# Values calls of two key tiles, one transpose of the row maxima and a longer loop body for TensorE, in a fused attention and feed-forward kernel

**Trace summary.** How to read it: one execution, slowest core, us unless ns; L and a number is a source line. 1 busy time by engine, 2 the same in 40 slices (tenths; PEclk the granted TensorE clock), 3 DMA queues, 4 the chain that set the end, 5 groups by cost and what they waited for, 6 DMA issues and landing times.

```text
span 1812.5 us, 33440 instructions
## 1 busy us (share of the span) xinstructions
PE 1700.6 (94%) x9704; PEld 1117.6 (62%) x9704; DVE 1274.2 (70%) x2422; ACT 1141.0 (63%) x2122; POOL 1395.0 (77%) x903
## 2 busy tenths in 40 slices
PE   5677999999999999999999999999999999999986
PEld 4343666666666666666666666666666666666654
DVE  4655777776777777677777767777776777777744
ACT  1345676666676666666666666666666676666653
POOL 0246888887898788789878878987887898688883
PEclk9789999999999999999999999999999999999999
DMA  4544455445445544544554454455445445445300
GB/s 107 94 93 93 94 118 91 100 100 108 104 100 112 98 98 95 108 106 99 111 96 100 96 107 105 97 114 95 101 96 108 104 99 112 88 98 105 71 25 24
DMA packets 114068, 175.20 MB, mean 97 GB/s; under 512 B 16704, under 2 KB 51136, under 8 KB 113856
## 3 DMA queue, kind: packets, MB, share of 16 engines
q1 hardware_dynamic: 113856, 172.62, 45.6%
HBM read 53.02 MB, written 16.78 MB: 39 GB/s over the span
## 4 chain that ended last, share of the span: by engine, by line
PE 84%; DMA 5%; issue 4%; DVE 3%; POOL 3%; ACT 2%; SPq 0%; ACTq 0%; POOLq 0%; DVEq 0%
PE ps_f L696 17%; PE ps_st L621 14%; PE ps_s L599 13%; PE ps_pv L636 13%; PE ps_f L710 10%; DMA g_stack<-c_rows 5%; PE ps_m L667 3%; PE ps_m L647 3%; PE ps_m L566 2%; PE ps_m L678 2%; PE ps_m L609 2%; PE ps_m L657 1%; POOL hid_lo L446 1%; PE ps_m L586 1%; PE ps_m L587 1%
## 5 line engine op out<-in xcount | busy, mean ns | idle before, releaser
L1003 DVE TENSOR_REDUCE row_neg<-ps_s 128x1 f32<-128x512 f32 x1024 | 687.5, 679 | 281.4 <-PE ps_s L599 274.8
L821 ACT ACTIVATE probs<-ps_st 128x512 f32<-128x512 f32 x1024 | 599.1, 597 | 281.1 <-PE ps_st L621 232.4
L416 POOL TENSOR_TENSOR tile_sum<-tile_sum,probs 128x1024 f32<-128x1024 f32 x256 | 607.1, 2388 | 8.6 <-ACT probs L821 8.6
L621 PE MATMUL ps_st<-g_stack,k_stack 100*128 100x512 f32 x1024 | 454.7, 445 | 24.3 <-issue 23.9
L599 PE MATMUL ps_s<-k_stack,g_stack 98*128 98x512 f32 x1024 | 421.1, 412 | 43.2 <-issue 17.3
L696 PE MATMUL ps_f<-x_t,gu_hi 128*128 128x512 f32 x1536 | 424.0, 399 | 6.3 <-DVE tanh_g L1050 3.7
L412 POOL TENSOR_TENSOR tile_sum<-probs 128x1024 f32<-128x1024 f32 x128 | 303.3, 2391 | 102.4 <-ACT probs L821 72.9
L696 PEld LDWEIGHTS ps_f<-x_t,gu_hi 128*128 128x128 f32 x1536 | 287.2, 189 | 79.0 <-DVE tanh_g L1050 6.6
L621 PEld LDWEIGHTS ps_st<-g_stack,k_stack 100*128 100x128 f32 x1024 | 196.5, 192 | 220.6 <-issue 134.2
L636 PE MATMUL ps_pv<-probs,x_v 128*32 128x512 f32 x2048 | 277.0, 613 | 0.0
L446 POOL TENSOR_TENSOR hid_lo<-hid,hid_hi 128x512 fp32r<-128x512 f32 x192 | 245.9, 1287 | 15.6 <-ACT hid_hi L862 15.1
(11 more groups left out here) (113 smaller groups left out, 1712.4 us busy)
## 6 DMA issues: line engine op xcount, KB each, us to landing
k_stack<-xt SPq DMA_DIRECT2D x256, 128.0 KB, 2.5
g_stack<-gt_hi SPq DMA_DIRECT2D x128, 256.0 KB
x_a<-in_L_attn_x SPq DMA_DIRECT2D x32, 512.0 KB, 5.8
k_stack<-xt SPq DMA_DIRECT2D x256, 64.0 KB, 2.1
g_stack<-gt_lo SPq DMA_DIRECT2D x64, 256.0 KB
x_v<-in_L_attn_x SPq DMA_DIRECT2D x64, 256.0 KB, 4.3
x_r<-in_L_attn_x SPq DMA_DIRECT2D x32, 512.0 KB, 5.1
out_x<-x SPq DMA_DIRECT2D x32, 512.0 KB, 2.6
```

Source lines behind the costliest of these rows:

```text
L416: nc.gpsimd.tensor_tensor(total, total, probs[:, here % RING, heads, :], ALU.add).then_inc(add_done, 1)
L621: mm(ps_st[:, j % 2, :], k_stack[0:ROWS, slot, k * P:(k + 1) * P], g_stack[0:ROWS, slot, :], start=True, stop=True).then_inc(st_ready, 1)
L821: nc.scalar.activation(probs[:, here % RING, j, :], ps_st[:, j % 2, :], ACT.Exp).then_inc(exp_done, 1)
L1003: v.tensor_reduce(row_neg[:, g, q, j:j + 1], ps_s[:, q % 2, :], AX.X, ALU.max, negate=True).then_inc(max_done, 1)
```

**Timings so far.**

- time, median of 3 (lowest to highest): 1816.13 us (1814.16 to 1819.2)
- profiled execution: its own time, its span: 1814.32 us, 1812.5 us
- TensorE busy (matmul): 1700.6 us, 94%
- GpSimd busy: 1395.0 us, 77%
- VectorE busy: 1274.2 us, 70%
- ScalarE busy: 1141.0 us, 63%
- mean granted clock of TensorE: 0.98
- DMA engines, mean busy share: 45.6%

**Reference program.**

```python
q, k, v = (_lowrank(xh, U, V, b) for ...)        # xh = x as (b, 512, 8 heads, 32)
scores = jnp.einsum('bqhd,bkhd->bhqk', q, k) / DH ** 0.5
attn = jax.nn.softmax(scores, axis=-1)
out = jnp.einsum('bhqk,bkhd->bqhd', attn, v)
x = _layernorm(x + out)
h = jax.nn.silu(x @ wg.T) * (x @ wu.T)           # hidden 768
x = _layernorm(x + h @ wd.T)
```

**Modification.**

`values` is called for two key tiles at once: key tiles 0 and 1 in a block of number 3 modulo 4 (lag 11), tiles 2 and 3 in a block of number 1 modulo 4 (lag 13), ahead of the sums of the probabilities. Before, it was called in every block, for one tile. `probs` holds four key tiles in place of three, and the waits on it are counted anew. The copy of the attention to SBUF moves one block later and behind the fourth exponential, ahead of the copy of `c_rows`. The row maxima are kept as (head, tile) in one row of 16, so one transpose replaces four, and the two copies and two DMAs behind it work on 16 partitions of 128 elements in place of 4 of 512. TensorE's program has eight peeled batches and a loop of four trips with six batches each; the other engines keep their loops of three batches.

```diff
-LAG_PV = 9
+LAG_PV = (11, 13)
+LAG_V = 6
...
+    PE_PEEL = 4 + (NB - 4) % (2 * RING)
+    PE_TRIPS = (NB - PE_PEEL) // (2 * RING)
...
-        probs = sb("probs", [P, RING, GH, SEQ])
+        probs = sb("probs", [P, T, GH, SEQ])
...
-        neg_hi = sb("neg_hi", [GH, SEQ], F32R)
-        neg_lo = sb("neg_lo", [GH, SEQ], F32R)
+        neg_hi = sb("neg_hi", [GH * T, P], F32R)
+        neg_lo = sb("neg_lo", [GH * T, P], F32R)
...
-        row_neg = sb("row_neg", [P, NG, T, GH])
+        row_neg = sb("row_neg", [P, NG, GH, T])
...
-                wait(sp, pv_done, (b.u(g) - 1) * T)
+                wait(sp, pv_done, (b.u(g) - 1) * 2)
...
-                        if b := at(s, i, LAG_PV - 3):
-                            load_v(b, (i - LAG_PV + 3) % BLOCKS // 4)
+                        if b := at(s, i, LAG_V):
+                            load_v(b, (i - LAG_V) % BLOCKS // 4)
...
-                for t in range(T):
-                    last = nc.tensor.transpose(ps_m[0:GH, 0, t * P:(t + 1) * P], row_neg[:, g, t, :], ident[:])
-                last.then_inc(negt_ready, 1)
+                nc.tensor.transpose(ps_m[0:GH * T, 0, 0:P], row_neg[:, g, :, :].rearrange("p j t -> p (j t)"),
+                                    ident[:]).then_inc(negt_ready, 1)
...
-            def values(s, i):
-                b, v = at(s, i, LAG_PV), (i - LAG_PV) % BLOCKS
-                if not b:
-                    return
-                g, k = v // 4, v % 4
-                here = (2 * b.r + g) * 4 + k
-                pe.wait_ge(exp_done, b.u(g) * (GH * T) + (k + 1) * GH)
-                if k == 0:
+            def values(s, i, pair):
+
+                b = at(s, i, LAG_PV[pair])
+                if not b:
+                    return
+                g = (i - LAG_PV[pair]) % BLOCKS // 4
+                pe.wait_ge(exp_done, b.u(g) * (GH * T) + (2 * pair + 2) * GH)
+                if pair == 0:
                     pe.wait_ge(xv_loaded[g], b.n * 16 + 16)
                     wait(pe, attn_copied, b.u(g))
-                for j in range(GH):
-                    h = g * GH + j
-                    last = mm(ps_pv[BLK * j:BLK * (j + 1), 0, :], x_v[:, k, h * DH:(h + 1) * DH],
-                              probs[:, here % RING, j, :], start=(k == 0), stop=(k == T - 1))
+                for k in (2 * pair, 2 * pair + 1):
+                    for j in range(GH):
+                        h = g * GH + j
+                        last = mm(ps_pv[BLK * j:BLK * (j + 1), 0, :], x_v[:, k, h * DH:(h + 1) * DH],
+                                  probs[:, k, j, :], start=(k == 0), stop=(k == T - 1))
                 last.then_inc(pv_done, 1)
...
-                    values(s, i)
+                    if i % 4 == 3:
+                        values(s, i, 0)
                     if i % 4 == 1:
+                        values(s, i, 1)
                         prob_sums(s, i)
...
-                for s in range(2, PEEL):
+                for s in range(2, PE_PEEL):
                     blocks(Step(s), general)
-                with pe.Fori(0, TRIPS) as trip:
-                    for c in range(RING):
-                        blocks(Step(PEEL + c, trip), general)
+                with pe.Fori(0, PE_TRIPS) as trip:
+                    rings = trip * 2
+                    for c in range(2 * RING):
+                        blocks(Step(PE_PEEL + c, rings), general)
...
-                    nc.scalar.copy(neg_hi[:], ps_m[0:GH, 0, :]).then_inc(neghi_done, 1)
+                    nc.scalar.copy(neg_hi[:], ps_m[0:GH * T, 0, 0:P]).then_inc(neghi_done, 1)
...
                 if j == 0:
-                    wait(act, pv_done, u * T + k - 2)
+                    wait(act, pv_done, (u - 1) * 2 + k // 2 + 1)
                 if j % 2 == 0:
-                    wait(act, add_done, u * (2 * (T - 1)) + (2 * k - 2 * (T - 1) if k < 3 else 0) + j // 2 + 1)
-                nc.scalar.activation(probs[:, here % RING, j, :], ps_st[:, j % 2, :], ACT.Exp).then_inc(exp_done, 1)
+                    wait(act, add_done, (u - 1) * (2 * (T - 1)) + 2 * (max(k, 1) - 1) + j // 2 + 1)
+                nc.scalar.activation(probs[:, k, j, :], ps_st[:, j % 2, :], ACT.Exp).then_inc(exp_done, 1)
...
-                    if i % 4 == 0:
+                    exps(s, i, 3)
+                    if i % 4 == 1:
                         copy_attention(s, i)
-                    exps(s, i, 3)
                     if i % 4 == 1:
                         copy_c(s, i)
...
-                    v.tensor_reduce(row_neg[:, g, q, j:j + 1], ps_s[:, q % 2, :], AX.X, ALU.max,
+                    v.tensor_reduce(row_neg[:, g, j, q:q + 1], ps_s[:, q % 2, :], AX.X, ALU.max,
                                     negate=True).then_inc(max_done, 1)
...
-                    v.tensor_tensor(neg_lo[:], ps_m[0:GH, 0, :], neg_hi[:].bitcast(F32), ALU.subtract).then_inc(neglo_done, 1)
+                    v.tensor_tensor(neg_lo[:], ps_m[0:GH * T, 0, 0:P], neg_hi[:].bitcast(F32), ALU.subtract).then_inc(neglo_done, 1)
```

More of the change, by code:

```diff
@@ L150, in build @@
         mid_sb = small("mid_sb", [BLK, H, DH + 1])
-        assert at_byte <= RING * GH * tile_bytes
+        assert at_byte <= T * GH * tile_bytes
         k_stack = sb("k_stack", [P, RING * GH, SEQ], F32R)
@@ L411, in add_tiles @@
                     wait(pool, sum_ready, u)
-                    nc.gpsimd.tensor_tensor(total, probs[:, (here - 1) % RING, heads, :], probs[:, here % RING, heads, :],
+                    nc.gpsimd.tensor_tensor(total, probs[:, 0, heads, :], probs[:, 1, heads, :],
                                             ALU.add).then_inc(add_done, 1)
@@ L415, in add_tiles @@
                     pool.wait_ge(add_done, u * (2 * (T - 1)) + 2 * (k - 2) + pair + 1)
-                    nc.gpsimd.tensor_tensor(total, total, probs[:, here % RING, heads, :],
+                    nc.gpsimd.tensor_tensor(total, total, probs[:, k, heads, :],
                                             ALU.add).then_inc(add_done, 1)
@@ L814, in exps @@
                 u = b.u(g)
-                here = (2 * b.r + g) * 4 + k
                 act.wait_ge(st_ready, u * (GH * T) + k * GH + j + 1)
                 if j == 0:
-                    wait(act, pv_done, u * T + k - 2)
+                    wait(act, pv_done, (u - 1) * 2 + k // 2 + 1)
                 if j % 2 == 0:
-                    wait(act, add_done, u * (2 * (T - 1)) + (2 * k - 2 * (T - 1) if k < 3 else 0) + j // 2 + 1)
-                nc.scalar.activation(probs[:, here % RING, j, :], ps_st[:, j % 2, :], ACT.Exp).then_inc(exp_done, 1)
+                    wait(act, add_done, (u - 1) * (2 * (T - 1)) + 2 * (max(k, 1) - 1) + j // 2 + 1)
+                nc.scalar.activation(probs[:, k, j, :], ps_st[:, j % 2, :], ACT.Exp).then_inc(exp_done, 1)
             def copy_attention(s, i):
-                if b := at(s, i, LAG_PV + 3):
-                    g = (i - LAG_PV - 3) % BLOCKS // 4
-                    act.wait_ge(pv_done, b.u(g) * T + T)
+                if b := at(s, i, LAG_PV[1]):
+                    g = (i - LAG_PV[1]) % BLOCKS // 4
+                    act.wait_ge(pv_done, b.u(g) * 2 + 2)
                     wait(act, proj_ready, b.u(g) - 1)
```

**Forecast.** TensorE, busy 94% of the span, was taken as the bound. Savings of 38, 15 and 14 us, together 67 (1749 us), less 20 to 25 us given back, led to a forecast of 1770 us, range 1746 to 1798.

**Effect.**

| | before | changed |
|---|---|---|
| median (lowest to highest), us | 1817.66 (1814.16 to 1822.0) | 1837.89 (1831.17 to 1839.5) |
| profiled execution: time, span, us | 1814.32, 1812.5 | 1839.17, 1837.4 |
| TensorE busy, us | 1700.6 | 1675.8 |

A forecast was written before the change was run, and what follows sets the result against it.

The forecast's parts named there:

- what leaves TensorE's stream counts nearly in full: Across TensorE's own stream: it stands idle almost only in 21.8 us of gaps and 7.6 us before the scores.
- What comes back: Blocks 0 and 2 modulo 4, losing some 1.1 us of values work each: 20 to 25 us given back as waiting.
- The c_rows part: Scores waiting for the c_rows DMA after a shortened block: about 0.4 us a batch, 12 us given back.
- The part of ScalarE and VectorE: ScalarE and VectorE lag where blocks are short: as much again as for c_rows, 12 us given back.
- The reason given for the c_rows part: c_rows transfer queues behind those of gt, which start before the longer block, so only part of 1.1 us becomes waiting.
- strongest way to the other side: Full c_rows latency costs both units 1.1 us (70 us), short blocks 10: about 1829 us; slower by over 0.3%: 0.06.
- Entries into the 32-column form: Values calls and sums: a unit keeps two of four entries, 0.3 us each over 64 units, 38 us saved.
- One transpose of the maxima: On the chain, four transposes take 0.44 us, one about 0.2; 0.23 us over 64 units, 15 us saved.
- The longer loop: TensorE's loop goes back three times in place of eight: five returns of 2.7 us, 14 us saved.

**Why the prediction was wrong.**

**The main cause.** The change is three changes, and they were told apart. With all of it but the pairing of the values calls the kernel takes 1780.67 us (0.9803 of before); with the pairing added it takes 1837.89 (1.0104). The pairing costs 55 us, because a values call, 1.1 us of TensorE's work, stood in places where TensorE would otherwise have had to wait for other engines. There it cost little or nothing. Moved into the next block, it costs 0.86 us in the new place, and in the old one a wait comes in for it, wholly or in part. Between these two kernels a batch grew from 51.15 to 52.67 us: 3.42 us came into blocks 1, 3, 5 and 7, 4.35 us (four calls of 1.09) left the other four blocks, 2.8 us of them came back as waiting, and the way from block 7 to block 0 got 0.4 us shorter. That makes some 43 of the 55 us; 11 more lie at the returns of TensorE's loop.

Block 0 shows it best. TensorE transposes x into its one miscellaneous PSUM bank (`ps_m`), ScalarE copies it, VectorE takes the rest, and only then may the transposes of x1 write the same bank. The timeline of the kernel before:

```profile
855.17 0.60 PE L566 MATMUL ps_m<-ident,x_a 128*128 128x128 f32 x4
855.81 0.59 ACT L788 CAST xt<-ps_m 128x512 fp32r<-128x512 f32 x1
856.17 1.06 PE L636 MATMUL ps_pv<-probs,x_v 128*32 128x512 f32 x8
856.43 0.69 DVE L989 TENSOR_TENSOR xt<-ps_m,xt 128x512 fp32r<-128x512 f32 x1 [0.36 <-ACT xt L788]
857.17 0.66 PE L678 MATMUL ps_m<-ident,x 128*128 128x128 f32 x4
```

VectorE is done at 857.12 and the values call gives way to the next transposes at 857.17: the bank came free just as the call ended, so no wait was listed. The same rows in the changed kernel:

```profile
330.77 0.60 PE L569 MATMUL ps_m<-ident,x_a 128*128 128x128 f32 x4
331.40 0.59 ACT L794 CAST xt<-ps_m 128x512 fp32r<-128x512 f32 x1
332.02 0.69 DVE L994 TENSOR_TENSOR xt<-ps_m,xt 128x512 fp32r<-128x512 f32 x1 [0.36 <-ACT xt L794]
332.86 0.63 PE L681 MATMUL ps_m<-ident,x 128*128 128x128 f32 x4 [1.02 <-DVE xt L994]
```

From start to start of the two groups of transposes it is 2.00 us before (855.17 to 857.17) and 2.09 here (330.77 to 332.86); the median of the 26 batches between 300 and 1700 us is 2.00 us in both kernels, and in both the second group starts some 0.06 us after VectorE is done. The chain over ScalarE and VectorE sets it, and in the changed kernel TensorE idles for 1.0 us of it.

The waits come without any longer call, too: when two values calls a batch, those of blocks 0 and 6, were simply left out of the kernel before, with its loop and transposes unchanged, TensorE had about 70 us less to do (by 1.1 us a call), three waits appeared that the changed kernel has, too (23.8 us for xt, 29.0 for c_rows, 8.5 for the exponentials, between 300 and 1700 us), and the time was 1819.14 us, not below the 1816.04 us of the kernel before. For blocks 2 and 4, behind which some 0.8 us a batch came back, it is argued from the same timelines and not shown by such a run.

**That what leaves TensorE's stream counts nearly in full: wrong.** This is the step that failed. The prediction took it from TensorE's being busy for 94% of the span and waiting little. That tells that work fills the time; it does not tell that the time would shrink with the work. The slack of the waits that the values calls covered is in no list of waits; it can be read only by following, in the timeline, when the awaited engine was done.

**What comes back: forecast 20 to 25 us, measured some 90.** This is the term of the sum that was mis-sized. The prediction gave back 0.4 us a batch for the scores that wait for the transfer of c_rows, and as much for ScalarE and VectorE, which lag where blocks are short. Measured in the changed kernel, of the 4.35 us that left blocks 0, 2, 4 and 6 of a batch, 2.8 us came back as waiting: all 1.09 us in block 0, some 0.9 behind block 6, 0.5 behind block 2 and 0.34 behind block 4. The c_rows part came out as forecast: its wait grew from 7.6 to 18.0 us between 300 and 1700 us, 0.4 us a batch. The part of ScalarE and VectorE was 2.4 us a batch and not 0.4: the bank in block 0, which the text didn't name, the exponentials twice (16.3 us in the list), and the rest behind block 4. The reason given for the c_rows part, a transfer that gets shorter as those of gt start earlier before it, is borne out weakly: from the end of ScalarE's copy of c_rows to the first scores of block 7 it is 5.20 us before and 4.98 in the changed kernel (medians). Together with the exponentials ahead of it the shortened block 6 kept only some 0.2 of its 1.1 us.

**The forecast of a slower kernel was in the text, by another way.** The prediction's own strongest way to the other side gave 1829 us, with both units of a batch losing 1.1 us at c_rows. That the measured time lies near is luck in the main: only one unit waits for c_rows, 0.4 us a batch longer than before; the rest is the bank in block 0 and the exponentials.

**Entries into the 32-column form: right in kind, a quarter too large.** Each run of matmuls in 32 columns of the array that stands alone has a way in and out. 0.3 us for each one saved was forecast; two tiles in one call cost 3.42 us more in four blocks where single calls gave 4.35 us, so 0.93 us a batch or 0.23 us for each of four entries, 30 us in place of 38. The Trainium skill, TensorEngine Tiling (Array Packing), Key Properties, says that changing the tiling mode drains TensorE. The 0.23 us here agree with a price for a change of form.

**One transpose of the maxima: near in sum, in part by luck.** 15 us were forecast, all of it in the batches; the transpose added to the longer loop took the time from 1799.44 to 1780.67 us. Of these 19 us, 0.33 us a batch or about 10 us are in the batch; the remainder lies in the first batches and at the loop's returns, where the granted clock fell at two of three with the longer loop alone and at none with the transpose added. In the batch itself 0.57 us left and 0.2 came back as a wait for hid_lo, which has a total of 4.0 us in the list of that kernel.

**The longer loop: right in sum.** 14 us forecast, 17 us measured for it alone. But five returns spared should then have given some 19.7 us at the average of 3.9 us (31.6 for eight); of the three that remain two are dearer than any old one, 7.0 and 6.6 us, and the granted clock fell behind both (below). With the values calls paired, the longer loop gave 30 us.

**The sum.** Forecast: 38 + 15 + 14 less 20 to 25. Measured: loop 17 and transpose 19 gained, pairing 55 lost, 19 us slower. The 55 us hold the 30 us that the saved entries gave.

**What to carry to other kernels.**

A busy engine isn't proof that its work counts. Before work is moved out of a place, look what the next instruction in that place is waiting for and when that engine is done, above all where several stages take turns on one PSUM bank: here the values call ended 0.05 us after the bank came free. And a cheap test of what a piece of work is worth is to leave it out for one run; here some 70 us of it were worth nothing. Covering one of several such waits needn't help either: with the transposes of block 0 moved apart, so that score matmuls stood between them, its 24 us of waiting vanished and the kernel took 1841.63 us, against 1837.89.

**What the runs showed of the hardware.**

Each return of TensorE's loop leaves a gap on TensorE that nothing in the profile releases. It was 1.5 to 4.2 us long: three gaps of 5.3 us in all with the paired calls in blocks 0, 2, 4 and 6, eight of 25.3 us in the changed kernel with the loop of three batches. The Trainium skill, Runtime: NRT & Kernel Launch, Instruction fetch mechanics, says that a taken branch to a page outside of those held must wait for the fetch of that page. The gaps agree with it, and no run here tells the fetch from anything else.

What wasn't expected is how differently the gaps cost. The rows are stretches with the busy time and number of instructions of PE, PEld, DVE, ACT and POOL, then the granted clock (1.00 is 2.4 GHz, 0.50 is 1.2 GHz), DMA share and GB/s. The first return of the changed kernel, a gap of 3.0 us:

```profile
751.90:755.90 4.00, 1.00 (x3) 0.83 (x3) 0.00 (x0) 0.00 (x0) 4.00 (x3) 0.76 0.04 8
755.90:759.90 4.00, 4.00 (x18) 3.65 (x17) 2.18 (x4) 1.20 (x2) 1.94 (x1) 0.50 0.00 0
```

and that of the kernel with everything but the pairs, where none of the three returns leaves a gap longer than 2.5 us:

```profile
730.90:734.90 4.00, 1.86 (x14) 1.83 (x15) 1.10 (x2) 0.60 (x1) 4.00 (x2) 1.00 0.04 10
734.90:738.90 4.00, 4.00 (x30) 2.56 (x29) 2.86 (x6) 2.44 (x5) 2.70 (x2) 1.00 0.01 2
```

In the first, TensorE did 18 matmuls in the 4 us behind the gap, at half the clock, in the other 30. The batches with the three returns took 6.6, 5.4 and 4.7 us more than an ordinary one in the changed kernel, and 2.4, 2.5 and 3.6 us in the kernel with everything but the pairs, where the clock stayed at 1.00 at all three. So some 11 of the 55 us between those two kernels lie at the returns, 2.8 of them in the batches behind. Why the gap itself is shorter in one kernel than in the other wasn't tried.

The length of a gap doesn't tell by itself whether the clock falls. In the kernel before it fell behind five of eight returns, one of them with a gap of 2.3 us, and stayed at 1.00 behind one of 2.9 us. It fell behind mere waits, too. These are the 4 us behind two waits for c_rows in the changed kernel, of 1.69 and 1.72 us:

```profile
803.15:807.15 4.00, 4.00 (x30) 2.74 (x34) 2.76 (x5) 1.86 (x4) 2.55 (x2) 1.00 0.56 217
1125.60:1129.60 4.00, 4.00 (x17) 3.69 (x18) 1.47 (x3) 0.49 (x2) 2.03 (x1) 0.57 0.54 209
```

After the first TensorE did 30 matmuls, after the second 17.
